# A new order of work on all engines of an audio tower, and its third-layer bias in three products

## What was changed

All five streams keep their operations but for the bias; the order inside a step is new, and many operations go to another stage (the pair index of the block that they stand in). The attention output, the sum `h2`, the second norm (`ln2`, `t2`) move from stage 1 to stage 2; the first norm's reduction and scaling move from stage 0 to stage 1; the gates' last products and their transposition from stage 2 to stage 3; four of the six gated products on VectorE from stage 3 to stage 4. The second batch's spread gates are now requested ahead of the first's. The bias of the third layer is made in three products of 128 columns, in place of six of 64.

Its core:

```diff
-        b3_mix = sb("b3_mix", [128, G, C])
+        b3_mix = sb("b3_mix", [128, NT, 2, C])
...
@@ sync
                 if on4:
                     sp.wait_ge(gates_out[slot], moved(p4, slot, 1))
+                    for half in range(2):
+                        ... .then_inc(gates_in[slot][1], 16)
                     for half in range(2):
                         ... .then_inc(gates_in[slot][0], 16)
-                    for half in range(2):
-                        ... .then_inc(gates_in[slot][1], 16)
...
@@ gpsimd
+                if on1:
+                    pool.wait_ge(VAR1.sem, VAR1.at(p1))
+                    nc.gpsimd.tensor_tensor(ln1[:, 1 - slot, 2, :], ln1[:, 1 - slot, 1, :], minus_half[0:TP, :], ALU.pow).then_inc(RSTD1.sem, 1)
+                if on2:
+                    if worked(p2 - 2):
+                        pool.wait_ge(RESIDUAL_COPIED.sem, RESIDUAL_COPIED.at(p2 - 2))
+                    pool.wait_ge(ATT_SCALED.sem, ATT_SCALED.at(p2))
+                    nc.gpsimd.tensor_tensor(h2[:, slot, :, :], hvb[:, slot, :, :], att[:, slot, :, 0:C], ALU.add).then_inc(H2.sem, 1)
...
+                    pool.wait_ge(VAR_EPS2.sem, VAR_EPS2.at(p2))
+                    nc.gpsimd.tensor_tensor(ln2[:, 2, :], ln2[:, 1, :], minus_half[0:TP, :], ALU.pow).then_inc(RSTD2.sem, 1)
...
-                if on0:
-                    pool.wait_ge(VAR1.sem, VAR1.at(p0))
-                    nc.gpsimd.tensor_tensor(ln1[:, slot, 2, :], ln1[:, slot, 1, :], minus_half[0:TP, :], ALU.pow).then_inc(RSTD1.sem, 1)
-                if on1:
-                    pool.wait_ge(VAR_EPS2.sem, VAR_EPS2.at(p1))
-                    nc.gpsimd.tensor_tensor(ln2[:, 2, :], ln2[:, 1, :], minus_half[0:TP, :], ALU.pow).then_inc(RSTD2.sem, 1)
...
@@ tensor
                     for j in range(NT):
-                        for b in range(2):
-                            i = nc.tensor.matmul(bt[b * C:(b + 1) * C, j * TP:(j + 1) * TP], b3_mix[:, b * NT + j, :],
-                                                 gateT[:, slot, :], start=False, stop=j == NT - 1, skip_group_check=True)
+                        i = nc.tensor.matmul(bt[:, j * TP:(j + 1) * TP], b3_mix[:, j, :, :].rearrange("p b c -> p (b c)"),
+                                             gateT[:, slot, :], start=False, stop=True, skip_group_check=True)
                     i.then_inc(THIRD_PRODUCT.sem, 1)
...
@@ vector, first block of a step
-                if on2:
-                    dve.wait_ge(L2_TURNED.sem, L2_TURNED.at(p2))
-                    V.tensor_copy(l2[:, slot, :, :], ...).then_inc(L2_COPIED.sem, 1)
+                if on3:
+                    dve.wait_ge(EXP_GAP.sem, EXP_GAP.at(p3))
+                    V.tensor_scalar(rs[:, 1 - slot, 8, :], rs[:, 1 - slot, 2, :], 1.0, None, ALU.add).then_inc(EXP_GAP_1.sem, 1)
...
+                if begun:
+                    dve.wait_ge(SET.sem, SET.at("vw", 0))
+                    V.tensor_copy(stack[:, V0:V0 + C], bh[0][:, 0:C])
+                    V.tensor_copy(kv_row[:, C:2 * C], bh[1][0:1, 0:C]).then_inc(SET.sem, 1)
...
+                if on4:
+                    dve.wait_ge(EXPERT2_PRODUCT_10.sem, EXPERT2_PRODUCT_10.at(p4))
+                    V.scalar_tensor_tensor(out=e2g[:, slot, 1, 0 * NT:1 * NT, :]..., ...).then_inc(GATED_10.sem, 1)
...
```

More of the change, by code:

```diff
@@ L384, in step @@
                                      ).then_inc(gates_in[slot][0], 16)
-                    for half in range(2):
[L387 to L393, removed]
+                if on0:
+                    if worked(p0 - 2):
+                        sp.wait_ge(X_TURNED0.sem, X_TURNED0.at(p0 - 2))
+                    if late(p0):
+                        load(p0, slot)
                 if on5:
@@ L465, in step @@
                 if on0:
-                    pe.wait_ge(x_ready[slot][0], loaded(p0, slot))
+                    pe.wait_ge(x_ready[slot][1], loaded(p0, slot))
                     if worked(p0 - 1):
                         pe.wait_ge(MOVED1.sem, MOVED1.at(p0 - 1))
+                    for j in range(NX // 2):
+                        i = nc.tensor.transpose(bx[:, j * TP:(j + 1) * TP],
+                                                x_in[:, slot, 3 + j, :, :].rearrange("p b c -> p (b c)"),
+                                                ident[0:TP, 0:TP])
+                    i.then_inc(X_TURNED1.sem, 1)
+                if on2:
+                    pe.wait_ge(KV_NORMED.sem, KV_NORMED.at(p2))
+                    for j in range(NT):
+                        i = nc.tensor.matmul(bt[0:TP, 2 * j * VW:2 * (j + 1) * VW], q2[:, slot, j, :], kvn[:, slot, :],
+                                             start=True, stop=True, skip_group_check=True)
+                    i.then_inc(ATTENDED.sem, 1)
+                if on3:
+                    pe.wait_ge(GATES_SUMMED.sem, GATES_SUMMED.at(p3))
+                    nc.tensor.transpose(bk[0][:, 0:TP], gate[:, 1 - slot, :], ident[0:TP, 0:TP]).then_inc(GATES_TURNED.sem, 1)
+                    if worked(p3 - 1):
+                        pe.wait_ge(GATED_10.sem, GATED_10.at(p3 - 1))
+                    nc.tensor.matmul(bh[0][:, 0:T], stack_hi[:, E0 + 0 * 128:E0 + 1 * 128],
+                                     l2[:, 1 - slot, 0 * NT:1 * NT, :], start=True, stop=False)
+                    nc.tensor.matmul(bh[0][:, 0:T], stack_lo[:, E0 + 0 * 128:E0 + 1 * 128],
+                                     l2[:, 1 - slot, 0 * NT:1 * NT, :], start=False, stop=True).then_inc(EXPERT1_PRODUCT_00.sem, 1)
+                if on0:
+                    pe.wait_ge(x_ready[slot][0], loaded(p0, slot))
+                    if worked(p0):
+                        pe.wait_ge(X_COPIED1.sem, X_COPIED1.at(p0))
                     for j in range(NX // 2):
@@ L499, in step @@
                                      l2[:, 1 - slot, 0 * NT:1 * NT, :], start=False, stop=True).then_inc(EXPERT1_PRODUCT_20.sem, 1)
+                if begun:
+                    pe.wait_ge(SET.sem, SET.at("vwc", 0))
+                    nc.tensor.matmul(bt[:, 0:1], centre, bq, start=True, stop=True).then_inc(SET.sem, 1)
+                if on1:
+                    pe.wait_ge(LOW1.sem, LOW1.at(p1))
+                    for b in range(2):
+                        for j in range(NT):
+                            to = (b * NT + j) * TE
+                            i = nc.tensor.transpose(bl[:, to:to + TP],
+                                                    hl1[:, 1 - slot, 2 * j + b, :, :].rearrange("p a c -> p (a c)"),
+                                                    ident16[0:TP, 0:TP])
+                    i.then_inc(L1_TURNED.sem, 1)
                 if on4:
@@ L589, in step @@
                     i.then_inc(KEYS_VALUES1.sem, 1)
+                if on3:
+                    nc.tensor.matmul(bh[1][:, 0:T], stack_hi[:, E0 + 2 * 128:E0 + 3 * 128],
+                                     l2[:, 1 - slot, 1 * NT:2 * NT, :], start=True, stop=False)
+                    nc.tensor.matmul(bh[1][:, 0:T], stack_lo[:, E0 + 2 * 128:E0 + 3 * 128],
+                                     l2[:, 1 - slot, 1 * NT:2 * NT, :], start=False, stop=True).then_inc(EXPERT1_PRODUCT_21.sem, 1)
+                if on0:
+                    pe.wait_ge(BN_AGGR.sem, BN_AGGR.at(p0))
+                    nc.tensor.matmul(bs[:, BN0:BN0 + 1], average, bn[:, slot, 0:1], start=True, stop=True).then_inc(BN_MEAN.sem, 1)
                 if on2:
-                    pe.wait_ge(ROUTER_RELU.sem, ROUTER_RELU.at(p2))
+                    pe.wait_ge(LOW2.sem, LOW2.at(p2))
                     for b in range(2):
-                        i = nc.tensor.matmul(by_tile[:, :, b, :], rh[:, slot, b, :], wr2[:, :], start=True, stop=True,
-                                             skip_group_check=True)
-                    i.then_inc(LOGITS.sem, 1)
+                        for j in range(NT):
+                            to = (b * NT + j) * TE
+                            i = nc.tensor.transpose(bl[:, to:to + TP],
+                                                    hl2[:, slot, 2 * j + b, :, :].rearrange("p a c -> p (a c)"),
+                                                    ident16[0:TP, 0:TP])
+                    i.then_inc(L2_TURNED.sem, 1)
                 if on1:
@@ L601, in step @@
                     i.then_inc(QUERIES.sem, 1)
+                if begun:
+                    pe.wait_ge(SET.sem, SET.at("mean", 0))
+                    nc.tensor.matmul(bh[0][:, 0:C + 1], ones[:, :], b_mix[:, :], start=True, stop=True).then_inc(BOUT.sem, 1)
                 if on0:
-                    pe.wait_ge(BN_AGGR.sem, BN_AGGR.at(p0))
-                    if worked(p0 - 2):
-                        pe.wait_ge(SHIFTED.sem, SHIFTED.at(p0 - 2))
-                    nc.tensor.matmul(bs[:, BN0:BN0 + 1], average, bn[:, slot, 0:1], start=True, stop=True).then_inc(BN_MEAN.sem, 1)
+                    pe.wait_ge(BN_VAR_C.sem, BN_VAR_C.at(p0))
```

(107 more changed lines are left out.)

638 lines of the change are left out of this document (255 added, 383 removed).

## What the kernel has to compute

```python
def reference(x, ...):
    h = _L0_tok_ref(x, ...)      # depthwise conv (5 taps, stride 2), batch norm, PReLU
    h = h + _L0_attn_ref(_layernorm(h), ...)
    h = h + _L0_ffn_ref(_layernorm(h), ...)
    return h

def _L0_attn_ref(x, W_qkv, b_qkv, W_out, b_out):
    q, k, v = split(x @ W_qkv + b_qkv)
    q, k = q - mean(q), k - mean(k)
    k2 = l2_normalize(k*k / (sum(k*k) + 1e-7), axis=-2)
    q2 = l2_normalize(q*q / (sum(q*q) + 1e-7), axis=-1)
    return (v + q2 @ (k2.T @ v) / sqrt(N)) @ W_out + b_out

def _L0_ffn_ref(f, ...):
    logits = softmax(relu(f @ router_w1 + router_b1) @ router_w2 + router_b2)
    routing_weights = softmax(top_2(logits))
    h1 = relu(einsum('bsd,edh->bseh', f, expert_w1) + expert_b1)
    h2 = relu(einsum('bseh,ehf->bsef', h1, expert_w2) + expert_b2)
    out = einsum('bsef,efo->bseo', h2, expert_w3) + expert_b3
    return sum of the two chosen experts' out * routing_weights
```

## The kernel as it stood

| | before |
|---|---|
| median of 3 runs | 365.99 us (365.77 to 367.52) |
| the profiled execution | 363.37 us, span 361.2 us |
| TensorE products busy | 310.3 us (86%), 2224 instructions |
| VectorE busy | 260.8 us (72%), 952 instructions |
| ScalarE busy | 219.5 us (61%), 504 instructions |
| GpSimd busy | 174.1 us (48%), 181 instructions |
| chain that ended last, by engine | PE 28%, POOL 25%, DVE 24%, issue 10%, ACT 6%, DMA 4% |

### Profiler output for the unedited kernel

The page is one execution under the profiler, slowest core; times in us unless marked ns, Lnnn a source line. Parts: engine busy times, 40 slices in busy tenths (PEclk is TensorE's granted clock), DMA queues, the critical chain, the costliest instruction groups (busy, mean ns, idle before and its releaser), DMA issues.

```text
span 361.2 us, 6828 instructions
## 1 busy us (share of the span) xinstructions
PE 310.3 (86%) x2224; PEld 210.6 (58%) x2224; DVE 260.8 (72%) x952; ACT 219.5 (61%) x504; POOL 174.1 (48%) x181
## 2 busy tenths in 40 slices
PE   1345759599999989999999999999999999988873
PEld 1234647375757666766666666667676767565332
DVE  5684456587969688787879797979797979474731
ACT  3234456576868675958585868676767676554210
POOL 0031644637373738383828383747465656543000
PEclk9999859699999999999999999999999999999999
DMA  4311000251617170617162625353444460606150
GB/s 106 76 44 43 2 0 1 65 110 35 139 40 157 29 167 19 152 40 157 30 147 44 140 51 129 62 122 71 106 87 101 92 148 3 149 4 147 37 141 21
DMA packets 43897, 29.03 MB, mean 80 GB/s; under 512 B 26888, under 2 KB 43880, under 8 KB 43880
## 3 DMA queue, kind: packets, MB, share of 16 engines
q1 hardware_dynamic: 43736, 28.80, 34.8%
q10 hardware_dynamic: 144, 0.01, 0.0%
HBM read 25.44 MB, written 3.36 MB: 80 GB/s over the span
## 4 chain that ended last, share of the span: by engine, by line
PE 28%; POOL 25%; DVE 24%; issue 10%; ACT 6%; DMA 4%; SPq 2%; POOLq 0%; ACTq 0%; DVEq 0%
POOL ln L451 5%; POOL at L431 4%; PE bt L684 4%; POOL ln L454 4%; POOL hl L424 4%; POOL kn L434 3%; POOL hl L414 3%; DVE att L1115 3%; ACT kvn L831 2%; PE bl L544 2%; PE bs L593 2%; DVE ks L939 2%; DVE ln L1124 2%; DVE e2g L1127 2%; DVE k L967 2%
## 5 line engine op out<-in xcount | busy, mean ns | idle before, releaser
L428 POOL TENSOR_TENSOR bn<-bn,minus_half 128x1 f32<-128x1 f32 x16 | 12.5, 778 | 98.4 <-DVE bn L964 98.4
L504 PE MATMUL bt<-e2g,w 128*64 128x375 f32 x192 | 33.8, 486 | 1.1 <-DVE e2g L1158 0.7
L899 DVE COPY l<-bl 128x750 f16<-128x750 f16 x16 | 8.8, 552 | 28.9 <-PE bl L516 28.9
L431 POOL TENSOR_TENSOR at<-at,minus_half 125x6 f32<-125x6 f32 x16 | 21.6, 1350 | 12.5 <-DVE at L1001 12.5
L724 ACT ACTIVATE sq<-h 125x384 f32<-125x384 f32 x16 | 8.4, 523 | 28.4 <-POOL h L448 28.4
L414 POOL TENSOR_TENSOR hl<-t,hl 125x384 f16<-125x384 f32 x16 | 14.7, 917 | 19.6 <-ACT hl L740 19.6
L451 POOL TENSOR_TENSOR ln<-ln,minus_half 125x6 f32<-125x6 f32 x16 | 21.3, 1331 | 5.3 <-DVE ln L1133 5.1
L504 PEld LDWEIGHTS bt<-e2g,w 128*64 128x64 f32 x192 | 12.3, 136 | 18.4 <-issue 11.0
L454 POOL TENSOR_TENSOR ln<-ln,minus_half 125x6 f32<-125x6 f32 x16 | 21.2, 1324 | 1.4 <-DVE ln L1149 1.4
L831 ACT ACTIVATE kvn<-bs,kn 64x66 f32<-64x66 f32 x32 | 9.9, 311 | 19.2 <-PE bs L667 19.0
L735 ACT ACTIVATE xT<-bx 128x375 f32<-128x375 f32 x16 | 13.4, 840 | 12.0 <-PE bx L489 12.0
(11 more groups left out here) (246 smaller groups left out, 1093.5 us busy)
## 6 DMA issues: line engine op xcount, KB each, us to landing
gb<-spread_gates SPq DMA_DIRECT2D x64, 281.2 KB, 5.5
x_in<-x_dram SPq DMA_DIRECT2D x64, 93.8 KB
out_dram<-y_out SPq DMA_DIRECT2D x32, 93.8 KB
spread_gates<-gateT SPq DMA_DIRECT2D x16, 17.6 KB
const_in<-squares_const SPq DMA_DIRECT2D x1, 192.0 KB, 2.5
stack<-stack_dram SPq DMA_DIRECT2D x1, 192.0 KB
w<-w_dram SPq DMA_DIRECT2D x1, 192.0 KB
stack<-stack_dram SPq DMA_DIRECT2D x1, 96.0 KB
```

The lines of the kernel that those rows point to most:

```text
L431: nc.gpsimd.tensor_tensor(at[:, 1, :], at[:, 0, :], minus_half[0:TP, :], ALU.pow)
L504: nc.tensor.matmul(bt[b * C:(b + 1) * C, 0:T], w3[:, j, :], e2g[:, slot, j, b * NT:(b + 1) * NT, :], start=j == 0, stop=False, skip_group_ ...
```

## Measured

The edit saved 2.8% of the run time.

The changed kernel takes 355.41 us (median of 4 runs, 354.86 to 356.47), the kernel before 365.88 us (4 runs, 364.32 to 367.52): a ratio of 0.9717, with an interval of 0.9669 to 0.9765. The profiled executions stand at 355.44 and 363.37 us, with spans of 353.7 and 361.2 us; the one of before was quicker than its median by 2.5 us, so the spans of the two traces differ by 7.5 us where the medians differ by 10.5.

What follows compares the result with a forecast made beforehand. A loop of waits through the engines' orders, not one engine's work, was taken to set the step. 366 - 10.4 (steps) - 1 (bias) + 1 (start and end) = 355.6, said as 355.5 us, range 345 to 366.

Steps and rivals of the forecast that it cites:

- The step falls by 0.8 us, in some 13 full steps: 10.4 us: Steady part: the step of 18.53 us falls to a likely 17.7, over some 13 full steps of 16.
- A loop through the orders of the engines, over GpSimd's powers, sets the step, not one engine's work: Steady step of 18.53 us: set by waits over TensorE, VectorE, GpSimd's powers (one of 1.19 us) and back to first-norm transposition.
- VectorE's 14.6 us are the floor: Steady step: VectorE's 14.6 us of work is the least a step can take; 17.7 us was held likely.
- The bias rows bring 1 us: Third layer's bias: three full-array products take 0.68 us against 0.74 for six half-array ones, 0.06 x 16 = 1 us gained.
- Start and end cost about 1 us: VectorE copies set-up columns ahead of the first taps and each pair ends later: about 1 us lost.
- The rival: Gates late by 1 us for the same step's first gated product: step about 19 us, time 372 us; slower had 0.12.

## Afterwards

### Why the time fell as forecast, and where the reasoning did not hold

The forecast was 355.5 us, the measured time 355.41 us, from 365.88. Not all of its steps held, and the closeness of the total is luck: by the traces the new order takes 9.7 us from twelve steps (10.4 forecast), the bias gives 1.4 us back (a gain of 1 forecast), and start and end cost 0.8 us (1 forecast), 7.5 us less in all. The other 3 us stand in the medians and in no trace.

**The cause of the gain.** The new order is the cause. With it alone, and the bias rows in six half-array products (64 columns) as before, the kernel took 355.70 us (ratio to before 0.9692, 0.9619 to 0.9765); with the three full-array products (128 columns) alone, in the old order, 365.96 us (ratio 1.0, 0.9973 to 1.0027). What the order took away is waiting of TensorE between its blocks: the new order alone brings the step (mean of ten) from 18.62 to 17.79 us, as eleven waits lose some 1.6 us together and seven others gain some 0.8 us. The two that lose most are ahead of the attention output, which now stands in the next step (0.31 us), and ahead of the first norm's transposition (0.40 us). Of the second, 0.12 us is one late step of the old kernel, in which a store landed late and GpSimd's residual copy, and all behind it, waited: that step took 19.90 us, the other nine 18.48.

**"The step falls by 0.8 us, in some 13 full steps: 10.4 us."** The step fell by 0.69 us from one kernel to the other, 0.80 by the order and 0.11 back by the bias. Twelve steps between the third layer's products of pair 0 and pair 12 give 8.3 us in the traces, 2.0 of it from the late step alone. The size held roughly; it had been taken as a likely part of the distance to VectorE's floor, not worked out, so part of the hit is luck.

**"A loop through the orders of the engines, over GpSimd's powers, sets the step, not one engine's work."** This step failed for the power that it named, that of a layer norm. With the two norm powers of 1.3 us replaced by multiplications of 0.2 us, the old order kept its step (18.65 against 18.59 us) and lost 1.8 us in all, and the new one kept 17.90 us. The old chain of waits had walked over them, since they were tied with two others: TensorE's own blocks, and a store whose landing GpSimd's residual copy awaits. A piece on the chain is worth only what it exceeds the next tied path by. What stays open is another stretch of the old chain, also there without the norm powers: from the router's logits it leaves TensorE for 6.4 us, over VectorE, the powers of the query and key norms (1.35 and 0.97 us) and ScalarE, and comes back at the attention output. No run shortened those two powers, so a loop over them is not excluded for the old order.

**"VectorE's 14.6 us are the floor."** That floor played no part. Nor did it stay: with as many instructions VectorE was busy 273.1 us in place of 260.8, 15.9 us a step, and why stays open. In the new order TensorE leaves hardly a gap: 72% of the chain is its own, and one more product of 0.63 us a step cost 7.0 us in the whole kernel (362.45 us). In the old order one cost 3.5 us (369.47 us), since 0.39 of its 0.63 us fell into waits that were there before. The reading that fits these runs is that TensorE's stream with its short waits sets the new step, and that the old one had more of them; what share of the old waits the stretch over the query and key norms causes stays open. The busy share had hidden this, at 98% in the old and 99% in the new.

**"The bias rows bring 1 us."** They cost. The forecast had rightly seen that the half-array products ran side by side, so that no half of the array lay idle; but it took 0.68 us for three full ones, from another block. They took 0.77 us against 0.74, and the block ahead of them 2.04 against 1.94 us: 0.13 us in the third layer, and 0.11 us a step, some 1.8 us over 16 steps by the traces. In the timed medians that doesn't show (355.41 us with the full-array products, 355.70 without), as runs scatter by more.

**"Start and end cost about 1 us."** The start got shorter by 1.4 us and the end longer by 2.2 us, 0.8 us in sum. The start scatters by as much: to the third layer's first product it took 85.2 us in the changed kernel and 88.0 us with the new order alone. The rival, that the gates come back too late for their product within the step, did not come about: no wait for that transfer is among those of the steady steps.

**What single waits are worth.** In the old order GpSimd's residual copy, moved behind the low half of the first norm's rows, gave 3.9 us (362.12 us, ratio 0.9894, 0.9864 to 0.9925), of which twelve steps show 1.7 us, 1.2 of it in the late step, which took 18.68 us in place of 19.90. Put back ahead of it in the new order, the same copy cost nothing (355.85 us): TensorE waited 0.12 us a step longer there, and 0.11 us less at the next block. So the gain can't be booked to one of the moves; how it is shared among the others was read from the trace and not tried. Open too are 3 of the 10.5 us: the profiled execution of the old kernel was 2.5 us below its median, and the spans of the two traces differ by only 7.5 us.

### What to carry to other kernels

On an engine whose products overlap, read the distance between starts, block by block, against the shortest that the same block shows elsewhere: that gives the waits which a busy share of 98% hides. Before a piece of the chain of waits is called the limit, look for the paths that arrive with it, or shorten it once; when several are tied, shortening one can give nothing, as 2.2 us less on GpSimd in each step left the step as it was here, and a small wait ahead of another wait on the same engine can cost nothing. Look at the steps one by one too: a mean can hold one late step. A product added where the engine is thought full, or thought free, measures its room at once.

### What was not expected of the hardware

Full-array float32 products directly behind half-array ones were not free to start here: the block of half-array products took 2.04 us in both orders where full-array ones followed, and 1.94 us in both where half-array ones did. The weight load of the first full-array product waited (weight loads of TensorE in the changed kernel, idle before in brackets):

```profile
212.57 0.75 PEld L552 LDWEIGHTS bt<-gateT,b_mix 128*128 128x128 f32 x6 [0.58 <-issue]
```

while a half-array load behind half-array products waits 0.17 us, as with the new order alone:

```profile
214.16 0.14 PEld L553 LDWEIGHTS bt<-gateT,b_mix 128*64 128x64 f32 x2 [0.17 <-issue]
```

The first full load begins only with its own product, at 212.57; a load of 128 columns takes 192 ns, one of 64 columns 136 ns. The Trainium skill, in TensorE: Matmul & The Clock Gate, section Packing small matmuls — row/col tiling, tells that products at different places of the array run at the same time. The trace agrees: six half-array products of 375 columns, issued as 12, take 1.94 us from start to start, while a full-array product of that width takes 0.63 us alone, so six would take 3.8 us one after another. Halving the number of products by filling the array thus saved nothing here.
